# A chunked memory stage in 32x32 diagonal blocks, with the inverses of the next chunk made beside the state steps

**Trace summary.** How to read it: one execution, slowest core, us unless ns; L and a number is a source line. 1 busy time by engine, 2 the same in 40 slices (tenths; PEclk the granted TensorE clock), 3 DMA queues, 4 the chain that set the end, 5 groups by cost and what they waited for, 6 DMA issues and landing times. The chain is left out here.

```text
span 9409.6 us, 109969 instructions
## 1 busy us (share of the span) xinstructions
PE 6565.9 (70%) x36292; PEld 3470.7 (37%) x36480; DVE 4731.6 (50%) x7361; ACT 3170.9 (34%) x6905; POOL 2124.2 (23%) x2294
## 2 busy tenths in 40 slices
PE   5677665668766787644556999967677666667677
PEld 3666651511244122211112444434244333334343
DVE  4545534356533665677773444444444555444444
ACT  2111023225433354233331122345354333345354
POOL 1222230322133220233341100033142000043241
PEclk7888776768887788877777687889898777788898
DMA  1000010122111110000000322111110000011110
GB/s 39 0 0 0 10 56 2 66 63 63 54 47 63 43 40 14 12 0 0 0 3 12 67 47 46 23 49 37 33 38 20 7 0 0 12 41 33 36 39 26
DMA packets 260733, 267.76 MB, mean 28 GB/s; under 512 B 113312, under 2 KB 190240, under 8 KB 258400
## 3 DMA queue, kind: packets, MB, share of 16 engines
q1 hardware_dynamic: 250080, 241.23, 9.9%
q0 software_dynamic: 10240, 21.25, 0.7%
HBM read 123.56 MB, written 71.66 MB: 21 GB/s over the span
## 5 line engine op out<-in xcount | busy, mean ns | idle before, releaser
L2036 PE MATMUL ps<-s_l2b_hc,ident 128*128 128x512 f32 x512 | 354.3, 830 | 403.2 <-DVE s_l2b_hc L2128 402.7
L2003 POOL TENSOR_TENSOR s_l2b_Bx<-s_l2b_du,s_l2b_B 128x512 f32<-128x512 f32 x256 | 409.8, 1624 | 620.5 <-DVE s_l2b_du L2116 375.1
L1869 DVE TENSOR_REDUCE s_l3l_negmax<-ps 128x4 f32<-128x512 f32 x256 | 175.0, 683 | 743.6 <-PE ps L1710 743.6
L1710 PE MATMUL ps<-s_l3l_qk 64*64 64x64 f32 (+1 forms) x5632 | 297.6, 255 | 289.6 <-DMA s_l3l_qk<-s_l3l_rope 270.6
L2123 DVE TENSOR_TENSOR_SCAN s_l2b_state<-s_l2b_decay,s_l2b_Bx 128x512 f32<-128x512 f32 x256 | 430.7, 1721 | 109.2 <-POOL s_l2b_Bx L2003 109.2
L1800 ACT ACTIVATE s_l3l_probs<-ps,s_l3l_biases,s_l3l_q_inverse 128x128 f32<-128x128 f32 x1024 | 455.6, 463 | 54.1 <-DVE s_l3l_biases L1871 53.6
L1648 POOL TENSOR_TENSOR s_l3l_probs<-s_l3l_probs,s_l3l_inverse 128x512 f32<-128x512 f32 x256 | 266.7, 1042 | 832.7 <-DVE s_l3l_inverse L1850 832.7
L1672 PE MATMUL ps<-s_l3l_hs,s_l3l_wqk 128*128 128x512 f32 x512 | 301.2, 694 | 195.7 <-DVE s_l3l_prod L1824 100.4
L1026 DVE TENSOR_REDUCE s_L3a_negmax<-ps 128x1 f32<-128x128 f32 (+3 forms) x512 | 236.0, 488 | 350.0 <-PE ps L862 347.7
L602 DVE TENSOR_REDUCE s_L1a_negmax<-ps 128x1 f32<-128x512 f32 x512 | 316.3, 681 | 145.2 <-PE ps L464 144.5
L877 PE MATMUL ps<-s_L3a_ks,s_L3a_qs 40*128 40x256 f32 (+3 forms) x1024 | 354.4, 597 | 31.4 <-DVE s_L3a_kvsq L1041 16.5
(11 more groups left out here) (673 smaller groups left out, 16026.0 us busy)
## 6 DMA issues: line engine op xcount, KB each, us to landing
s_l3l_qk<-s_l3l_rope SPq DMA_DIRECT2D x1024, 64.0 KB, 2.0
scratch_rope<-s_L3a_rope SPq DMA_DIRECT2D x32, 512.0 KB, 2.8
s_L3a_qs<-scratch_rope SPq DMA_DIRECT2D x64, 128.0 KB
s_L3a_ks<-scratch_rope SPq DMA_DIRECT2D x64, 128.0 KB
s_L0e_slots<-scratch_sent SPq DMA_DIRECT2D x16, 396.0 KB, 6.8
s_L1e_slots<-scratch_sent SPq DMA_DIRECT2D x16, 396.0 KB, 6.2
scratch_square<-s_L1a_rows SPq DMA_DIRECT2D x24, 256.0 KB, 3.1
scratch_parts<-s_L1a_split SPq DMA_DIRECT2D x16, 384.0 KB, 3.1
```

The source lines that it names most:

```text
L1710: mm = pe.matmul(out[rows, P * k + at:P * k + at + size], t["qk"][rows, b % 2, c, 64 * m:64 * m + 64], t["qk"][rows, b % 2, 4 + c, key:key ...
L2003: pool.tensor_tensor(t["Bx"][:, n % 2, k, :], t["du"][:, k, :], t["B"][:, n % 2, :], ALU.mult).then_inc(s["bx_ready"], 1)
L2036: pe.matmul(ps[:, 4 + k, :], g["ident"][:, :], t["hc"][:, (n - 1) % 2, k, :], start=(n == 1), stop=(n == STATES)).then_inc(s["summed"], 1)
```

**Old kernel.**

- median of three runs: 9413.75 us (9409.73 to 9447.94)
- the profiled execution: 9411.23 us, span 9409.6 us
- PE busy (matmul): 6565.9 us, 70%, 36292 instructions
- DVE busy: 4731.6 us, 50%
- ACT busy: 3170.9 us, 34%
- POOL busy: 2124.2 us, 23%
- granted clock, mean: 0.808 of full speed

**Computes.**

```python
# per head, chunks of C = 64; rk are normalized keys, wk the same, one position later
L = tril(exp(diffs * log_gamma))
A0 = -where(strict, einsum('bnid,bnjd->bnij', wk, wk) * L, 0.0)
A = inv(eye - A0)
intra = where(strict, einsum('bnid,bnjd->bnij', rk, wk) * L, 0.0)
def step(S, inp):
    v_new = A_i @ v_i - (A_i @ wk_i) @ S
    o_i = rkg_i @ S + intra_i @ v_new
    S = gamma_C * S + wkg_i @ v_new
    return (S, o_i)
...
return out + (alpha * o) @ Wr.T
```

**Change tried.** The blocks are kept compact: 32 columns for each sequence, with the four heads on the four partition groups. A product is now 32 matmuls of 32x32 by 32 columns (8 sequences by 4 heads), each on one diagonal tile of the array. All 8 sequences go through one instruction on VectorE, ScalarE and GpSimd. The inverse works in nine steps for each of the two sub-chunks `a` of a chunk, and its products mask by level what they made before; the turned copy of the inverse comes from VectorE's 32x32 transposes and no longer from TensorE. The inverses of chunk `c + 1` are made step by step between the state steps of chunk `c`; TensorE's program for that is unrolled over the 8 chunks. Before the loop, the norms of all sequences are gathered on rows, so that there are two square roots and two reciprocals in place of eight each, and the residual sum goes to GpSimd inside the loop.

```diff
+CHUNK = 2 * SUB
+CHUNKS = T // CHUNK
+STEPS = 9
...
+    compact = ([P, BATCH, SUB], F32)
+    tensors = {"ww": ([P, P], F32), "wr": ([P, P], F32), "tables": ([P, 11, SUB], F32), "cols": ([P, 4], F32), "scalars": ([P, 6], F32), "rowsel": ([P, SUB], F32), "rowpick": ([P, P], F32),
+               "rk": ([P, BATCH, T + 1 + CHUNK], F32), "v": ([P, BATCH, T], F32), "norms": ([P, 2, T], F32), "o": ([P, BATCH, T], F32), "kt": ([P, BATCH, T], F32), "vt": ([P, BATCH, T], F32),
+               "masks": ([P, 3, SUB], F32), "Kn": ([P, BATCH, CHUNK + 1], F32), "K": ([P, BATCH, CHUNK], F32), "KG": compact, "KT": ([P, BATCH, CHUNK], F32), "RG": ([P, BATCH, CHUNK], F32),
+               "NT": ([P, 2, BATCH, SUB], F32), "TT": ([P, 2, 2, BATCH, SUB], F32), "P1": ([P, 2, BATCH, SUB], F32), "F": ([P, 2, BATCH, SUB], F32), "I": ([P, 2, BATCH, SUB], F32),
...
+            def keys_of_next(k):
+                for a in range(2):
+                    pool.wait_ge(s[f"products{a}"], count(k, STEPS, 1 - STEPS))
+                c, ahead = k
+                pool.tensor_copy(t["Kn"][:, :, :], t["rk"][:, :, bass.ds(c * CHUNK + ahead * CHUNK, CHUNK + 1)]).then_inc(s["next_keys"], 1)
+
+            def keys_of_state(k):
+                c, ahead = k
+                at = lambda shift, n: bass.ds(c * CHUNK + (ahead * CHUNK + shift), n)
+                pos = lambda n: table(POS).rearrange("p (o m) -> p o m", o=1).broadcast_to([P, n, SUB])
+                pool.wait_ge(s["vr_ready"], count(k, 2, 0))
+                pool.tensor_copy(t["K"][:, :, :], t["rk"][:, :, at(0, CHUNK)]).then_inc(s["keys_ready"], 1)
+                pool.tensor_tensor(t["KG"][:, :, :], t["rk"][:, :, at(SUB, SUB)], pos(BATCH), ALU.mult).then_inc(s["keys_ready"], 1)
+                pool.wait_ge(s["u_ready"], count(k, 2, 0))
+                for sub in range(2):
+                    pool.tensor_tensor(t["RG"][:, :, SUB * sub:SUB * sub + SUB], t["rk"][:, :, at(SUB * sub + 1, SUB)], pos(BATCH), ALU.mult).then_inc(s["keys_ready"], 1)
+                tail = col(GTAIL).rearrange("p (o m) -> p o m", o=1).broadcast_to([P, BATCH, CHUNK])
+                pool.tensor_tensor(t["KT"][:, :, :], t["kt"][:, :, at(0, CHUNK)], tail, ALU.mult).then_inc(s["keys_ready"], 1)
+
...
+                keys_of_next((c, 2))
+                residual(c)
+                keys_of_state((c, 1))
...
+            def products(out, lhsT, rhs, opens=False, closes=False):
+                for b in range(BATCH):
+                    for r in TILES_OF:
+                        mm = pe.matmul(out(r, b), lhsT(r, b), rhs(r, b), start=not closes and (b == 0 or not opens), stop=not opens and (b == BATCH - 1 or not closes))
+                return mm
+
+            cols = lambda b: slice(SUB * b, SUB * b + SUB)
+
+            def inverse(k, a, i):
+                pe.wait_ge(s[f"taken{a}"], count(k, STEPS, i))
+                if i == 0:
+                    pe.wait_ge(s["next_keys"], count(k, 1, 1))
+                    mm = products(lambda r, b: ps[r, a, 64 * b:64 * b + SUB + 1], lambda r, b: t["Kn"][r, b, SUB * a:SUB * a + SUB], lambda r, b: t["Kn"][r, b, SUB * a:SUB * a + SUB + 1])
+                elif i % 2:
+                    mm = products(lambda r, b: ps[r, 2 + a, cols(b)], lambda r, b: t["NT"][r, a, b, :], lambda r, b: t["TT"][r, a, 0, b, :])
+                elif i < STEPS - 1:
+                    mm = products(lambda r, b: ps[r, 2 + a, cols(b)], lambda r, b: t["TT"][r, a, 1, b, :], lambda r, b: t["P1"][r, a, b, :])
+                else:
+                    mm = products(lambda r, b: ps[r, 2 + a, cols(b)], lambda r, b: t["P1"][r, a, b, :], lambda r, b: t["TT"][r, a, 1, b, :])
+                mm.then_inc(s[f"products{a}"], 1)
+
+            vr, o, vn, u = ((lambda r, b, bank=bank: ps[r, bank, cols(b)]) for bank in (4, 5, 6, 7))
+            of = lambda name: (lambda r, b: t[name][r, b, :])
+            half = lambda name, e: (lambda r, b: t[name][r, b, SUB * e:SUB * e + SUB])
+
+            def new_values(c, e):
+                pe.wait_ge(s["vr_taken"], START + c * 2 + (e + 1))
+                pe.wait_ge(s[f"taken{e}"], START + c * STEPS + STEPS)
+                products(vn, lambda r, b: t["F"][r, e, b, :], of("VR")).then_inc(s["vn_ready"], 1)
+                pe.wait_ge(s["o_taken"], START + c * 2 + e)
+                pe.wait_ge(s["keys_ready"], START + c * 5 + 4)
+                if e:
+                    pe.wait_ge(s["state_ready"], START + c * 3 + 2)
+                products(o, of("Z" if e else "S"), half("RG", e), opens=True)
+
+            def update(c, e):
+                pe.wait_ge(s["vn_taken"], START + c * 2 + (e + 1))
+                pe.wait_ge(s["keys_ready"], START + c * 5 + 5)
+                products(u, half("KT", e), of("VN")).then_inc(s["u_ready"], 1)
+
+            def output(e):
+                products(o, of("VN"), lambda r, b: t["I"][r, e, b, :], closes=True).then_inc(s["o_ready"], 1)
+
+            def state(c, i):
+                if i == 0:
+                    pe.wait_ge(s["state_ready"], START + c * 3)
+                    pe.wait_ge(s["keys_ready"], START + c * 5 + 2)
+                    products(vr, half("K", 0), of("S")).then_inc(s["vr_ready"], 1)
+                elif i == 1:
+                    new_values(c, 0)
+                elif i == 2:
+                    update(c, 0)
+                elif i == 3:
+                    output(0)
+                    products(vr, half("K", 1), of("S"), opens=True)
+                    pe.wait_ge(s["state_ready"], START + c * 3 + 1)
+                    products(vr, of("KG"), of("gU"), closes=True).then_inc(s["vr_ready"], 1)
+                elif i == 4:
+                    new_values(c, 1)
+                elif i == 5:
+                    update(c, 1)
+                elif i == 6:
+                    output(1)
+
...
+            for b in range(BATCH):
                 pe.wait_ge(s["squared"], START + b + 1)
-                pe.wait_ge(s["std_ready"], START + b)
-
-                pe.matmul(ps[:, 0, :], table(BLK), t["square"][:, 0, :], start=True, stop=True).then_inc(s["norm_ready"], 1)
-                pe.wait_ge(s["v_taken"], START + b)
-                pe.matmul(ps[:, 1, :], t["ww"][:, :], h[:, batch_cols(b)], start=True, stop=True).then_inc(s["v_ready"], 1)
+                pe.matmul(ps[TILES_OF[b % 4], b // 4, :], t["rowsel"][:, :], t["o"][:, b, :], start=True, stop=True).then_inc(s["sums_ready"], 1)
+            values(0)
+            values(1)
+            for b in range(BATCH):
+                pe.wait_ge(s["inverse_ready"], START + b // 4 + 1)
+                pe.wait_ge(s["rk_ready"], START + max(b - 3, 0))
+                r = TILES_OF[b % 4]
+                pe.matmul(ps[:, 2 + b % 4, :], t["rowpick"][r, :], t["norms"][r, b // 4, :], start=True, stop=True).then_inc(s["spread_ready"], 1)
...
+            for i in range(STEPS):
+                inverse((0, 0), 0, i)
+                inverse((0, 0), 1, i)
+            for c in range(CHUNKS):
+                for i in range(STEPS):
+                    if c + 1 < CHUNKS:
+                        inverse((c, 1), 0, i)
+                        inverse((c, 1), 1, i)
+                    state(c, i)
+            pe.wait_ge(s["o_taken"], START + 2 * CHUNKS)
+            pe.wait_ge(s["state_ready"], START + 3 * CHUNKS)
+            for b in range(BATCH):
+                pe.matmul(ps[:, b, :], t["wr"][:, :], t["o"][:, b, :], start=True, stop=True).then_inc(s["wr_ready"], 1)
 
...
+            for half in range(2):
+                act.wait_ge(s["sums_ready"], START + 4 * half + 4)
+                act.activation(t["norms"][:, half, :], ps[:, half, :], ACT.Sqrt).then_inc(s["std_ready"], 1)
...
+            def piece(c, e, at):
+                act.wait_ge(s["vn_ready"], START + c * 2 + (e + 1))
+                act.activation(t["VN"][:, :, :], lower(6), ACT.Copy).then_inc(s["vn_taken"], 1)
+                act.wait_ge(s["o_ready"], START + c * 2 + (e + 1))
+                act.activation(t["o"][:, :, at], lower(5), ACT.Copy, scale=col(ALPHA)).then_inc(s["o_taken"], 1)
...
+                own(vec.tensor_scalar(t["norms"][:, half, :], t["norms"][:, half, :], 1e-12, None, ALU.max))
+                own(vec.reciprocal(t["norms"][:, half, :], t["norms"][:, half, :]), s["inverse_ready"], half + 1)
...
+            def inverse(own, k, a, i):
+                T1, Tt, P1 = t["TT"][:, a, 0, :, :], t["TT"][:, a, 1, :, :], t["P1"][:, a, :, :]
+                done = (s[f"taken{a}"], count(k, STEPS, i + 1) - START)
+                vec.wait_ge(s[f"products{a}"], count(k, STEPS, i + 1))
+                gram = lambda at: ps[:, a, :].rearrange("p (b m) -> p b m", b=BATCH)[:, :, at:at + SUB]
+                if i == 0:
+                    for out, n in ((T1, 0), (Tt, 1), (t["NT"][:, a, :, :], 2)):
+                        own(vec.tensor_tensor(out, gram(0), spread(t["masks"][:, n, :]), ALU.mult))
+                    own(vec.tensor_tensor(T1, T1, spread(table(EYE)), ALU.add))
```

(225 more changed lines are left out.)

58 lines of the change are left out of this document (5 added, 53 removed).

**Effect.** The edit saved 6.8% of the run time.

The kernel takes 8777.56 us in the median of four runs (8771.89 to 8806.96), against 9421.12 us of the kernel before in the runs taken beside it. The ratio is 0.9319, with a 95% interval of 0.929 to 0.9349: 644 us less. The profiled execution of the changed kernel, 8806.96 us, is the longest of its four runs, so the stage is compared by its own start and end and not by the whole span.

A forecast was written before the change was run, and what follows sets the result against it. TensorE's issue of small products was to bound the memory loop: 393 us, plus 6 us a pass and 40 us, about 475 us, 520 less; another 35 us saved around it. Expected 8860 us, range 8740 to 9060.

The forecast's parts named there:

- set-up and end: Around the memory stage's loop: six reciprocals of 3.35 us go, with table loads and residual sums, another 35 us saved.
- The change takes the inverse off the chain: Memory stage: each sub-chunk chains key blocks, inverse and state with exposed hand-overs, 62 us each; the inverse leaves that chain.
- TensorE's issue of small products becomes the limit: Memory stage's loop: 232 groups of 32, 7424 pairs of weight load and matmul on TensorE, set the time, 393 us.
- The price of a product: TensorE in the memory loop: 53 ns per overlapped pair, from 5632 matmuls on 64x64 tiles in 297.6 us.
- Waits beside it: Memory loop: exposed inverse first steps and pass ends, 6 us a pass; first inverses and last state, another 40 us.
- VectorE: Memory loop: some 42 operations per chunk at 0.4 us each, 17 us beside 49 us on TensorE, mostly hidden.
- The lower clock: TensorE in the memory loop: a lower granted clock could bring a pair near 80 ns, losing about 200 us of gain.
- The strongest way to a slower kernel: Memory loop: small matmuls do not overlap, 255 ns each, 1893 us; kernel near 10,300 us; chance of slower 0.03.

**Why the prediction was right, and where its reasons were wrong.**

**Main cause.** The memory stage is 630 us shorter because its work went into compact blocks, not because the inverses are made between the steps of the state. TensorE's busy time in the loop fell from 709.5 to 227.2 us, since a matmul on a 32x32 tile is short and overlaps with those behind it: 64 records follow each other in 0.85 us, 13.3 ns each. Its waits for other engines fell from 288.3 to 10.4 us; 170.7 us of them had been waits for GpSimd, which built block-diagonal matrices after each state (250.8 us of GpSimd work in the loop, now 43.9 us). With the order of inverse and state undone, and the compact blocks kept, the loop took 435.2 us against 429.9 us and the kernel 8788.48 us against 8777.56 us. The compact blocks brought wider instructions of the other engines and transposes on VectorE with them, and no run took these apart. Another 62 us came from set-up and end, where 35 us had been forecast.

**"The change takes the inverse off the chain": this step failed.** It was the reason given for the gain, and it is worth 5 us of the loop. The forecast saw a chain of exposed hand-overs (waits of one engine for another's result), but TensorE had waited for others in 288.3 of 997 us and had worked in 709.5. With the step undone its waits for VectorE and GpSimd came to 43 us, not to the 288 us of before, as each product, each mask and each block became cheaper; and most of the 43 us fell into time in which TensorE would have stood still anyway, as its idle time without a releaser fell by 36 us.

**"TensorE's issue of small products becomes the limit": the engine was right, the limit was not named.** What sets the pace is the arrival of TensorE's instructions. Its program is written out over the eight chunks; it comes in blocks of 16 KB, one every 3.73 us (115 in 429.3 us), and the 256 instructions of a block are executed in 1.7 us (128 x 13.3 ns). With two thirds of each inverse in a small hardware loop, 28 blocks fewer were fetched, idle time without a releaser fell from 157.8 to 103.3 us, and no gap of that length was left inside the loop. With half of the matmuls left out and 57 blocks fetched the loop took 234.3 us. What the program would take with no gaps at all was not measured: a loop over whole chunks was not run.

**The price of a product: near by luck, as two errors cancelled.** The forecast took 53 ns per matmul from 64x64 tiles of a later stage and multiplied it by 7424. That row counts records, and a float32 matmul leaves two, so the same rule would have given 787 us for the 14848 records here. A record costs 13.3 ns of TensorE, a quarter of the forecast price; with the fetch gaps a matmul comes to 58 ns (429.3 us over 7424). The range held, but not by its reasoning.

**Waits beside it: over-priced.** 6 us of exposed hand-overs in each pass and 40 us for the first inverses and the last state were added to 393 us. A pass took 53.6 us (375.0 over 7), which is its 14.5 blocks at 3.69 us; the first inverses and the last state took 32.3 and 22.0 us, together 54.3 us for as many blocks as one pass has. So next to nothing was left of the 82 us of added waits: the hand-overs hide in the gaps. The pace of the blocks made the products 36 us dearer than forecast (429 against 393 us). The two errors together put the forecast for the loop, 475 us, 46 us too high.

**VectorE: right.** 17 us per pass were expected and 18.1 us measured (126.36 over 7), in 40 operations where some 42 were counted, most of 0.42 us where 0.4 us was estimated.

**The lower clock: it came, and the price feared with it did not.** In the kernel before the granted clock rose in the loop, to 0.81 on average. In the changed one it stood at 0.50, 1.2 GHz, before the loop began and stayed there, with TensorE busy in 227 of 429 us, in bursts between gaps. The forecast held 200 us of the gain at risk for that, at 80 ns for a product; 58 ns were measured. The same loop at the higher clock was not run. In the run with the small hardware loop the clock stood at 1.00 in parts of three passes, and there one product started 0.73 us after the one before it, against 0.92 us for the same two products at 0.50 in another pass. Whether the blocks would come faster at the higher clock is not shown.

**The strongest way to a slower kernel**, that small matmuls do not overlap and cost 255 ns each, did not occur: one record still spans 236 ns, but the next starts 13.3 ns later.

**What to carry to other kernels.**

Before a program of an engine is written out, count its instructions against the work in them: here 256 instructions were executed in 1.7 us and arrived only every 3.7 us, so about half of the engine's time went to waiting for them, and overlap between engines was worth 5 us of 435. When a stage is already paced by one engine's instruction stream, cut instructions (or keep a small body in a hardware loop) ahead of hiding waits. And when a price is taken from a row, look whether the row counts the program's operations or the records that they leave.

**What the runs showed of the hardware.**

Idle time that the profile calls "issue", in gaps mostly of 1.5 to 2.2 us after every 128 load-and-matmul pairs of records, was TensorE waiting for its instructions: 193.8 us in 114 gaps beside 115 packets of 16 KB on the instruction queue. A small hardware loop that kept every product and took 28 packets away took 54.5 us of this idle time with them. The packets themselves keep a DMA engine busy for little (0.019 x 16 x 429 us over 115 is 1.13 us per packet), so the 3.73 us are not the transfer alone. The Trainium skill, "Runtime: NRT & Kernel Launch", section "Instruction fetch mechanics", gives blocks of 16 KiB with 256 instructions each, and the count here agrees. The Trainium skill also says there that the cost of crossing a block's boundary is "mostly hidden"; here it was not, at about 1.7 us for each boundary, and the measurement decides.

The same section of the Trainium skill gives TensorE room for 2048 instructions. The kernel before agrees: its loop body had some 1275 instructions (5100 records of each kind over 8 passes) and left 5 packets on the queue in 980 us. By that figure of the Trainium skill a loop over whole passes, 29 groups or 3712 instructions, would be too long, as an estimate; no run here shows it.
